# Order of work around the single blocks of a routed expert network: rows turned two blocks ahead, ScalarE and VectorE reordered

### What is the reference?

```python
scores = jnp.einsum('btd,ed->bte', x, gate_w)
topk_scores, topk_idx = jax.lax.top_k(scores, 2)
topk_probs = jax.nn.softmax(topk_scores, axis=-1)
total_probs = jnp.sum(jax.nn.one_hot(topk_idx, 8) * topk_probs[..., None], axis=-2)
h12 = jnp.einsum('btd,ehd->bteh', x, w12)          # x is the layer-normed row
h1, h2 = (h12[..., :512], h12[..., 512:])
hidden = jax.nn.silu(h1) * h2
expert_out = jnp.einsum('bteh,edh->bted', hidden, w3)
y = jnp.sum(total_probs[..., None] * expert_out, axis=-2)
return x_residual + y
```

### What does the change do?

Only the order of the last loops of ScalarE, VectorE and TensorE changes; each operation, its operands and its waits stay. TensorE turns the rows of block `j + 2` behind the second half product of block `j` and ahead of the output product of block `j - 1`, where it turned those of block `j + 1` ahead of the first half of block `j` (between the same two groups but for the output product, in the steady run of the loop). In the slots 38 and 39 the output product goes behind the second half product. ScalarE rounds the hidden values of block `j - 1` ahead of the first stage half of block `j + 1`, and rounds the turned rows late in the turn of the loop. VectorE does the same with the remainders, and normalises three blocks ahead.

```diff
 ScalarE
-            for j in range(PAIRS, SLOTS + 1):
-                if exists(j + 1):
-                    round_x(j + 1)
-                    stage_high(j + 1, 0)
+            round_x(PAIRS + 1)
+            stage_high(PAIRS + 1, 0)
+            scale_y(PAIRS - 1)
+            silu_single(PAIRS)
+            stage_high(PAIRS + 1, 1)
+            round_x(PAIRS + 2)
+            for j in range(PAIRS + 1, SLOTS + 1):
                 if j == SLOTS - 1:
                     silu_half(j, 0)
-                if j > PAIRS:
-                    round_hidden_single(j - 1)
-                if j in (PAIRS, SLOTS - 1):
-                    scale_y(j - 1)
+                round_hidden_single(j - 1)
+                if exists(j + 1):
+                    stage_high(j + 1, 0)
                 if j == SLOTS - 1:
                     silu_half(j, 1)
                 elif exists(j):
                     silu_single(j)
                 if exists(j + 1):
                     stage_high(j + 1, 1)
-                if j not in (PAIRS, SLOTS - 1):
-                    scale_y(j - 1)
+                if exists(j + 2):
+                    round_x(j + 2)
+                scale_y(j - 1)
 VectorE
-            for j in range(PAIRS, SLOTS + 1):
-                if exists(j + 1):
-                    rest_of_x(j + 1)
-                if exists(j + 2):
-                    normalise(j + 2)
-                if exists(j + 1):
-                    keep_meta(j + 1)
-                    stage_low(j + 1, 0)
+            normalise(PAIRS + 2)
+            rest_of_x(PAIRS + 1)
+            keep_meta(PAIRS + 1)
+            stage_low(PAIRS + 1, 0)
+            gated_single(PAIRS)
+            stage_low(PAIRS + 1, 1)
+            rest_of_x(PAIRS + 2)
+            normalise(PAIRS + 3)
+            keep_meta(PAIRS + 2)
+            for j in range(PAIRS + 1, SLOTS + 1):
                 if j == SLOTS - 1:
                     gated_half(j, 0)
-                if j > PAIRS:
-                    rest_of_hidden_single(j - 1)
+                rest_of_hidden_single(j - 1)
+                if exists(j + 1):
+                    stage_low(j + 1, 0)
                 if j == SLOTS - 1:
                     gated_half(j, 1)
                 elif exists(j):
                     gated_single(j)
                 if exists(j + 1):
                     stage_low(j + 1, 1)
+                if exists(j + 2):
+                    rest_of_x(j + 2)
+                if exists(j + 3):
+                    normalise(j + 3)
+                if exists(j + 2):
+                    keep_meta(j + 2)
 TensorE
-            for j in range(PAIRS, SLOTS + 1):
-                if exists(j + 1):
-                    turn_x(j + 1)
+            turn_x(PAIRS + 1)
+            hidden_single(PAIRS, 0)
+            output(PAIRS - 1)
+            hidden_single(PAIRS, 1)
+            turn_x(PAIRS + 2)
+            for j in range(PAIRS + 1, SLOTS + 1):
                 if exists(j):
                     hidden_single(j, 0)
-                if j == PAIRS:
-                    output(j - 1)
-                else:
-                    turn_hidden(j - 1)
-                if j in (SLOTS - 1, SLOTS):
-                    output_single(j - 1)
+                turn_hidden(j - 1)
                 if exists(j):
                     hidden_single(j, 1)
-                if PAIRS < j < SLOTS - 1:
-                    output_single(j - 1)
+                if exists(j + 2):
+                    turn_x(j + 2)
+                output_single(j - 1)
```

### What does the profiler show before the change?

How to read it: one execution, slowest core, us unless ns; L and a number is a source line. 1 busy time by engine, 2 the same in 40 slices (tenths; PEclk the granted TensorE clock), 3 DMA queues, 4 the chain that set the end, 5 groups by cost and what they waited for, 6 DMA issues and landing times.

```text
span 471.4 us, 11085 instructions
## 1 busy us (share of the span) xinstructions
PE 452.3 (96%) x3500; PEld 432.6 (92%) x3500; DVE 347.3 (74%) x925; ACT 281.2 (60%) x527; POOL 203.5 (43%) x179
## 2 busy tenths in 40 slices
PE   5899999999999999999999999999999999999993
PEld 5798999999899998999999999999999999987772
DVE  5898787788898788767776776776777667677770
ACT  2556555556666565656656656665665666566751
POOL 3113676677757476343244234224323233424222
PEclk9999999999999999999999999999999999999998
DMA  7786789976343495434325324423522442332222
GB/s 242 246 278 166 265 260 329 306 243 206 111 125 107 60 302 102 66 52 89 48 46 83 58 48 64 76 47 51 89 50 47 80 60 35 50 55 47 35 28 31
DMA packets 39689, 55.22 MB, mean 117 GB/s; under 512 B 4432, under 2 KB 35280, under 8 KB 38608
## 3 DMA queue, kind: packets, MB, share of 16 engines
q1 hardware_dynamic: 25776, 35.49, 24.6%
q0 software_dynamic: 13296, 18.23, 22.5%
q10 hardware_dynamic: 560, 0.79, 0.5%
HBM read 29.44 MB, written 25.05 MB: 116 GB/s over the span
## 4 chain that ended last, share of the span: by engine, by line
PE 86%; DVE 7%; ACT 2%; issue 2%; DMA 1%; POOLq 0%; SPq 0%; ACTq 0%; DVEq 0%
PE psHa L1609 19%; PE psHb L1609 19%; PE psY L1632 19%; PE psO L1505 5%; PE psO L1529 3%; PE psX L1592 3%; PE psSE L1472 2%; PE psR L1557 2%; PE psKV L1484 2%; PE psY L1672 2%; PE psKV L1511 2%; PE psHa L1646 2%; PE psHb L1646 2%; DMA leni<-length 1%; PE psX2T L1547 1%
## 5 line engine op out<-in xcount | busy, mean ns | idle before, releaser
L582 POOL DMA_INDIRECT out_rows<-yb,meta x71 | 115.5, 1626 | 191.1 <-ACT yb L736 153.5
L1072 DVE TENSOR_TENSOR stage<-w,stage 128x1024 fp32r<-128x1024 f32 x78 | 95.6, 1225 | 36.7 <-ACT stage L708 36.2
L1609 PE MATMUL psHb<-xt,stage 128*128 128x256 f32 x768 | 99.7, 286 | 0.4 <-ACT th L689 0.4
L1632 PE MATMUL psY<-w,ht 128*128 x768 | 97.9, 283 | 0.8 <-DVE ht L1082 0.8
L1609 PE MATMUL psHa<-xt,stage 128*128 128x256 f32 x768 | 97.7, 283 | 1.0 <-DVE xt L1062 1.0
L1632 PEld LDWEIGHTS psY<-w,ht 128*128 128x128 f32 x768 | 94.6, 192 | 1.2 <-issue 1.0
L1609 PEld LDWEIGHTS psHa<-xt,stage 128*128 128x128 f32 x768 | 94.4, 192 | 1.3 <-DVE xt L1062 1.2
L1609 PEld LDWEIGHTS psHb<-xt,stage 128*128 128x128 f32 x768 | 93.9, 191 | 0.5 <-issue 0.5
L708 ACT ACTIVATE stage<-w 128x1024 fp32r x78 | 82.6, 1059 | 11.1 <-issue 3.5
L555 POOL DMA_INDIRECT expert_rows<-x,idx x64 | 64.5, 1008 | 37.1 <-DVE idx L958 21.4
L1078 DVE TENSOR_TENSOR sil<-sil,psHb 128x512 f32<-128x512 f32 x32 | 22.0, 687 | 44.7 <-ACT sil L723 44.5
(11 more groups left out here) (191 smaller groups left out, 605.3 us busy)
## 6 DMA issues: line engine op xcount, KB each, us to landing
xb<-expert_rows SPq DMA_DIRECT2D x32, 272.0 KB, 3.6
w<-w_experts SPq DMA_DIRECT2D x8, 1024.0 KB, 7.4
w<-w_experts SPq DMA_DIRECT2D x8, 512.0 KB, 5.2
out_rows<-x SPq DMA_DIRECT2D x16, 256.0 KB, 2.6
x<-x_in SPq DMA_DIRECT2D x15, 256.0 KB, 3.5
expert_rows<-tail SPq DMA_DIRECT2D x9, 272.0 KB
cx<-context SPq DMA_DIRECT2D x16, 120.0 KB, 4.5
out_rows<-yb,meta POOLq DMA_INDIRECT x71, 4.1
```

What stands on the lines that cost most here:

```text
L582: pool.indirect_dma_start(out_d, bass.IndirectOffsetOnAxis(ap=meta[:, k % MR, h, NE:NE + 1].bitcast(I32), axis=0), yb[:, k % 2, h, :], Non ...
L1072: dve.tensor_tensor(stage[h][:, 1, :, :], w12[:, ds(e, 1), :, h * PAIR:(h + 1) * PAIR].rearrange("p a b c -> p (a b) c"), stage[h][:, 0, : ...
L1609: mm = pe.matmul(psH[h][:, m, side, :], stage[h][:, wpart, 2 * c + side, m * P:(m + 1) * P], xt2[:, j % 2, xpart, c, :], start=n == 0, sto ...
L1632: mm = pe.matmul(psY[:, h, :], ht[:, hpart, c, h * P:(h + 1) * P], w3_flat[:, ds(w + (wpart * W3 + c * D), D)], start=c == 0 and h == 0 an ...
```

### What were the times without the change?

| | |
|---|---|
| time, median of 3 runs | 473.3 us (472.76 to 473.89) |
| the profiled execution: time, span | 473.19 us, 471.4 us |
| busy share of the span: PE, PEld, DVE, ACT, POOL | 96%, 92%, 74%, 60%, 43% |
| granted TensorE clock of the execution | 0.997 |
| single blocks, from their first half product to the last output product | 419.8 to 465.6 us |
| PE busy in 419.7:433.2, 433.2:455.4, 455.4:465.7 | 11.58 of 13.50, 21.72 of 22.20, 7.66 of 10.30 us |
| an output product (12 matmuls) that waits for nothing inside; those of blocks 33 to 36 | 1.70 us; 2.04 to 2.05 us |
| start of the last add on POOL, end of the span | 466.99 us, 471.4 us |

### What did the forecast say?

TensorE was taken to bound the single blocks, with stalls in its stream. Gains of 0.3 us in the steady blocks and 0.7 at the end summed to 1.0 us less: 472.3 us, between 471.3 and 473.4.

### Did it help?

The edit saved 0.51% of the run time.

| | before | changed |
|---|---|---|
| median of 5 runs, us | 473.89 (472.76 to 474.61) | 471.20 (470.76 to 472.08) |
| ratio of the changed kernel to before | | 0.9949, 95% interval 0.9929 to 0.9969 |
| the profiled execution: time, span, us | 473.19, 471.4 | 472.08, 470.4 |

The change makes the kernel faster by 0.5% (0.3 to 0.7%), some 2.4 us.

A forecast was written before the change was run, and what follows sets the result against it.

The forecast's parts named there:

- 0.3 in the steady run of single blocks: Blocks from 34 on: one stall cured, another opened, 5.4 to 5.6 us a block against 5.56; 0.3 us less.
- 0.7 at the end: From block 38's first product to the end: 15.3 us against 16.0, serial adds leaving 0.7 us of 2.
- the spacing of the serial adds: Last adds, when they wait for each other: 4.59 us from start to start, then 4.41 us to the end.
- a stall of 0.34 us: Output product on TensorE: lasts 2.04 us where 1.70 would do, hidden values' remainder behind a stage remainder; cured in blocks 33 to 36.
- one guessed term: ScalarE, from rounding the hidden values until the staging can start: 0.7 to 0.9 us, by the register load behind a silu.
- The way to the other side: ScalarE's register load and first stage half wait cost more: 5.9 us a block, 474.0 us in all; slower given 0.10.

The follow-up runs named there:

- the second profile: The whole change run once more, unaltered, on another chip, against the kernel before: 471.23 us, ratio 0.9950, span 469.5 us.
- the steady part alone: Changed kernel with the last block's order put back (block 37's output product and scaling ahead of block 38's second half): 472.72 us, ratio 0.9982 to the kernel before.

### Why the change gained 2.4 us where 1.0 was predicted

The prediction gave 472.3 us, a gain of 1.0 made of 0.3 in the steady run of single blocks and 0.7 at the end. The kernel took 471.20 us, 2.4 us less by the ratio of 0.9949 (0.9929 to 0.9969), and just under 471.3, the low end of the stated range. The direction and the chains of waits were right; the failed steps are two terms of the sum, both too small: 0.3 us for the steady run, where the trace has 0.87, and the spacing of the serial adds, taken as 4.59 us, where it was 3.84 to 4.10.

**Main cause: the order at the end.** In the kernel before, TensorE multiplied block 37 with its second weights ahead of block 38's second half and waited three times in the last 10 us (0.92, 0.71 and 0.92 us). With that output product behind the second half product two of the waits (0.92 and 0.71) are gone; the one ahead of the very last product stays, at 0.92 us. From block 38's first product to the last one's end it takes 7.95 us instead of 10.23. Changed alone in the kernel before, this took the time to 0.9959 of it (0.9944 to 0.9974), 1.9 us of the 2.4. The rest of the change alone gave 0.9982 (0.9969 to 0.9994), 0.85 us.

By the medians these are smaller: 2.1 us for the whole change (471.23 against 473.28), 1.4 for the end alone (471.90 against 473.34), 0.6 for the rest alone (472.72 against 473.34). The ratios hold something besides the chains of waits. Of 46 executions with the old order at the end (34 of the kernel before, 12 of the rest alone) 15 had a mean granted TensorE clock of 0.991 to 0.993, and by the medians these took 0.8 to 1.3 us more than the others of the same kernel on the same chip. Of 41 executions with the new order at the end none was below 0.995. None of those 15 was profiled, so what lowered the clock, and whether the waits at the end have a part in it, is not shown.

**The serial adds, right as a mechanism, mis-sized.** It was said that the last adds would hold the end, each waiting for the landing of the one before. That is so for the last add: in both profiles of the changed kernel it waited for a landing, and with the add of block 37 left out it was released by its data instead, started at 463.89 us instead of 465.97 (465.12 in the second profile), and the span was 468.1 us instead of 470.4 (469.5). The term that failed is the 4.59 us from one add to the next. It came from a single row of the kernel before that named a landing as releaser. But that add's data were ready at the same time: the scaling ended at 460.75, and 0.76 us later, the usual delay, is 461.51, and the add began at 461.52. The landing came 3.9 us after the start at 456.93, at 460.83, and where a landing does end the wait the next add starts 0.26 us behind it. So this row is the spacing of the data, not of the adds. In three variants of the change a row names a landing in the same way (starts at 460.68, 460.78 and 466.18), and each is within 0.01 us of its data plus 0.76. In five profiles a landing of 3.6 to 3.8 us truly was the last to come, and there the next add started after 3.84 to 4.10 us. Predicted was the end 15.3 us after block 38's first product, against 16.0 before; the span ended 14.7 us after it in the second profile of the change, and 14.6 and 14.2 in two variants with the same end. In the second profile that is 6.3 to block 37's add, as predicted, 4.05 to the last one and 4.4 to the end. The first profile, with a landing of 5.7 us, had 15.9, so the way to the end varies by 1.7 us, more than the prediction's whole gain.

By the Trainium skill (DMA: Bandwidth & Descriptors, Anatomy of one DMA — SWDGE (gpsimd) path) the fixed cost of such a DMA is about 2 us, most of it the wait until the target memory has confirmed the last byte. The traces show such a wait behind the last packet, but a smaller one: in the slow add of the changed kernel, started at 455.91, the last three packets moved between 460.5 and 460.8 us and the landing was counted at 461.61, 0.9 us later; in the same add of the kernel before, started at 456.93, the packets ended near 460.3 and the landing came at 460.83, 0.5 us later.

**The steady run, too pessimistic in one term.** The step said that a stall of 0.34 us in each output product would be cured, that another would open in front of the first half product, and that a block would take 5.4 to 5.6 us against 5.56. The loop was named rightly: turning, rounding, staging, its remainder, half product, turning. Its one guessed term, from the rounding to the start of the staging, was taken as 0.7 to 0.9 us by a silu that had 0.89; it was 0.66. Summed from the trace, 0.68 + 0.66 + 1.21 + 1.33 + 1.46 = 5.34 us. Over the four blocks from 34 to 38 that brings block 38 forward by 0.87 us and not 0.3.

**What in the steady run does it.** The prediction credited the order of ScalarE and VectorE alone, and cured the stall by it. With the stage half put first again on both, TensorE's output products took 2.04 us as before, and still a block took 5.33 us and block 38 started at 454.52 us as with the whole change. With only the turns put back in front of the half product a block took 5.34 us and the median was the whole change's, 471.23 us. There are two loops of waits. With the stage half first the loop runs through the output product and whatever stands between that and the next half product: 5.57 us with the turning of the rows there, 5.33 without. With the hidden values first it runs through the staging, past the output product and the turning: 5.34 us. Either part breaks the slow loop, and the second one then gains nothing. That the two remaining loops are equally long (5.33 and 5.34 us) follows from nothing that the runs show; it may be a coincidence of this kernel's durations.

**What was right.** As forecast, nothing moved up to block 34 (433.24 and 433.26 us), and the 1.06 us wait of block 33 for its second stage half is there in both. The way to the other side, 5.9 us a block, did not occur in any run.

What stays open is why the add of block 36 lands after 3.9 us in one execution and 5.7 in another. The profiles show where the time goes: of the 1.8 us more, 1.4 passed before its last packet moved (4.8 us after the start instead of 3.4), with a few stragglers behind the others, and 0.4 behind it.

### What carries over to other kernels?

When a chain ends in serial transfers, find their spacing where the transfer was truly the last to come: add landing time and handover yourself, and compare with the time at which the data were ready; the releaser that a row names can be the wrong one of two. When a wait moves from one product to the next one, write down both loops term by term; a vanished stall says nothing, since here it came back in full (2.04 us) with no loss. And look at the last block by itself: an order that fills the steady run can leave the end with three waits, and putting an output product that must wait for its operand behind an independent half product gained about twice what the steady part did.

### What did the runs show of the hardware?

- The landing of one 128-row accumulating add took 3.6 to 3.9 us in most cases among the single blocks and 4.0 to 5.7 us in others with the same data volume; for the add of block 36 it was 3.9, 5.7, 5.0, 5.5, 3.9, 4.7 and 4.5 us in the profiles of the kernel before, the change, the order at the end alone, the steady part alone, the stage half first, the change again, and the turns put back. In the profile of the change the next add started 0.26 us after the landing (461.61 and 461.87).
- From start to start, a ScalarE staging came 0.64 to 0.66 us after a rounding that had waited and 0.47 to 0.89 us after a silu; both took 0.58 to 0.60 us. The staging reads the number of its expert into a register first, and one row does not give what that costs.
- Among the adds of the single blocks, GpSimd's issue took 1.55 us wherever no stage remainder ran on VectorE beside it. Longer ones, 1.61 to 1.88 us, all ran beside one for some 0.2 to 0.5 us (in the changed kernel the issues started at 450.53 with 1.71 and at 455.91 with 1.68, the remainders at 449.59 and 454.94 and 1.22 to 1.23 long). But others with 0.2 to 0.4 us beside one took 1.55 too (446.03 in the kernel before). The Trainium skill (GPSIMD Engine Reference, Specifications) states that GpSimd shares its SBUF interface with VectorE, with contention by VectorE instructions that have two SBUF inputs, as this one has. No run tried this by itself, and the times match it only in part, so it is not a shown cause.
